# Edge-network products and scoring steps of a graph network in a new order on TensorE and ScalarE

## The edit

In the sort, the attributes are turned into a bank of their own (`xin`), which also takes the first layer; the second and third layer go to one of two banks (`xout`). `fc2` of group g and the turning of group g+1 stand in the first pair, `fc3` of group g and `fc1` of group g+1 in the third. The records of a group are weighted at that group's end, all but the first one-hots of the next group are made after the first pair and the rest at the head of the group, and SyncE loads the attributes a group earlier, with a semaphore of their own. In scoring there are two banks each for the turned one-hots and the turned messages, the destination rows have two banks in place of four, ScalarE copies the query half of them to SBUF (`qs`), and the steps of all engines stand at new distances. `skewed` takes a number of leading turns to unroll (`peel`). The diff, cut to its core:

```diff
-        xps = [ps(f"xps{u}", [P, 512]) for u in range(2)]
+        xin = ps("xin", [P, 512])
+        xout = [ps(f"xout{u}", [P, 512]) for u in range(2)]
...
+                def step(i, his, first, last):
                     for u in range(2):
                         g = i * 2 + u
-                        if after is not None:
-                            sp.wait_ge(s_pick, (after * 2 + u + 1) * PAIRS + LOOKS)
-                        for k in range(2):
-                            at = krow[k, 0:1, 0:1]
-                            sp.dma_start(rowb[:, u, k, :, :].rearrange("p t e -> p (t e)"),
-                                         bass.AP(tensor=at.tensor, offset=at.offset + g * (SG * P), ap=[[0, P], [1, SG * P]])).then_inc(s_rb[u], 16)
-                        if after is not None:
-
-                            sp.wait_ge(s_xt, after * 2 + u + 1)
-                            sp.wait_ge(s_p16, after * 2 + u + 1)
-                        for lo, hi in ((0, 112), (112, rows_hi)):
-                            for buf, view in ((ea, ea_v), (ea16, ea16_v)):
-                                sp.dma_start(buf[lo:hi, u, :, :], view(lo, hi, g)).then_inc(s_ea[u], 16)
-                        if after is not None:
-
-                            sp.wait_ge(s_sc[u], (after + 1) * 2 * SG * 16)
+
+                        sp.wait_ge(s_xt, g + 2)
+                        load_attr(NG - 2 if last and u == 1 else g + 3, 1 - u, his[u])
+                        sp.wait_ge(s_pick, (g + 1) * PAIRS + LOOKS)
+                        load_rows(g + 2, u)
+                        sp.wait_ge(s_p16, g + 1)
+                        load_attr16(g + 2, u, his[0])
+
+                        if not (first and u == 0):
+                            sp.wait_ge(s_sc[1 - u], (i + u) * (2 * SG * 16))
                             sp.sem_inc(s_free, 1)
...
                 def weights(g, u):
-                    v = 1 - u
                     dve.wait_ge(s_m3, g + 1)
-                    nc.vector.tensor_tensor(rec[:, v, :, 0:C], xps[v][:, :].rearrange("p (t c) -> p t c", c=C),
+                    nc.vector.tensor_tensor(rec[:, u, :, 0:C], xout[u][:, :].rearrange("p (t c) -> p t c", c=C),
                                             bcast(w1[:, bass.ds(g * SG, SG)], 2, [P, SG, C]), ALU.mult).then_inc(s_rec, 1)
...
+                        for part in range(HALF0):
+                            onehots(g + 1, 1 - u, part)
+                        dve.wait_ge(s_e16[u], (i + 1) * 32)
...
-                            for part in (2 * c, 2 * c + 1):
-                                if part < NK:
+                            if c == 0:
+                                for part in range(HALF0, NK):
                                     onehots(g + 1, 1 - u, part)
-                            if c == 1:
-                                weights(g, u)
+                        weights(g, u)
                         dve.wait_ge(s_pick, (g + 1) * PAIRS + LOOKS)
                         nc.vector.tensor_tensor(pos[:, u, :, :], cnt[:, u, :, :], sel[:, u, :, :], ALU.add).then_inc(s_pos, 1)
-                weights(NG, NG % 2)
...
-                        pool.wait_ge(s_rec, g + 4)
+                        pool.wait_ge(s_rec, g + 3)
...
+                def take_attr(g):
+                    act.wait_ge(s_xt, g + 1)
+                    nc.scalar.copy(eaT[:, :], xin[:, :]).then_inc(s_xc, 1)
+
+                def first_layer(g):
+                    act.wait_ge(s_m1, g + 1)
+                    nc.scalar.activation(h1[:, :], xin[:, :], ACT.Silu, bias=bb[:, 0:1]).then_inc(s_h1, 1)
                 turn_copy(0, 0)
                 keycols(0, 0)
 
                 act.wait_ge(s_kc, 1)
                 nc.scalar.activation(warm[:, :], keycol[:, 0, 0, 0:1], ACT.Silu)
+                take_attr(0)
+                first_layer(0)
                 with act.Fori(0, NG // 2) as i:
                     for u in range(2):
                         g = i * 2 + u
                         v = 1 - u
-                        act.wait_ge(s_xt, g + 1)
-                        nc.scalar.copy(eaT[:, :], xps[u][:, :]).then_inc(s_xc, 1)
-                        act.wait_ge(s_m1, g + 1)
-                        nc.scalar.activation(h1[:, :], xps[u][:, :], ACT.Silu, bias=bb[:, 0:1]).then_inc(s_h1, 1)
+                        act.wait_ge(s_m2, g + 1)
+                        nc.scalar.activation(h2[:, :], xout[u][:, :], ACT.Silu, bias=bb[:, 1:2]).then_inc(s_h2, 1)
+                        take_attr(g + 1)
 
                         act.wait_ge(s_pick, g * PAIRS + LOOKS)
                         keycols(g + 1, v)
                         turn_copy(g + 1, v)
-                        act.wait_ge(s_m2, g + 1)
-                        nc.scalar.activation(h2[:, :], xps[u][:, :], ACT.Silu, bias=bb[:, 1:2]).then_inc(s_h2, 1)
+                        first_layer(g + 1)
...
+                def turn_attr(i, v):
+
+                    pe.wait_ge(s_ea[v], (i + 1) * 32)
+                    for q in range(SG // 2):
+                        m = nc.tensor.transpose(xin[:, q * P:(q + 1) * P],
+                                                ea[:, v, 2 * q:2 * q + 2, :].rearrange("p t c -> p (t c)"), K.ident[:, :])
+                    m.then_inc(s_xt, 1)
+
+                def first_layer(g):
+                    pe.wait_ge(s_xc, g + 1)
+                    nc.tensor.matmul(xin[:, :], w1d[:, :], eaT[:, :], start=True, stop=True).then_inc(s_m1, 1)
...
-                                pe.wait_ge(s_ea[u], (i + 1) * 64)
-                                pe.wait_ge(s_rec, g + 2)
-                                for q in range(SG // 2):
-                                    m = nc.tensor.transpose(xps[u][:, q * P:(q + 1) * P],
-                                                            ea[:, u, 2 * q:2 * q + 2, :].rearrange("p t c -> p (t c)"), K.ident[:, :])
-                                m.then_inc(s_xt, 1)
+                                pe.wait_ge(s_h1, g + 1)
+                                pe.wait_ge(s_rec, g + 1)
+                                nc.tensor.matmul(xout[u][:, :], w2d[:, :], h1[:, :], start=True, stop=True).then_inc(s_m2, 1)
+                                turn_attr(i + u, v)
                             if c == 1:
                                 pe.wait_ge(s_one, (g + 1) * NK + 2)
                                 turn(g + 1, v)
-                                pe.wait_ge(s_xc, g + 1)
-                                nc.tensor.matmul(xps[u][:, :], w1d[:, :], eaT[:, :], start=True, stop=True).then_inc(s_m1, 1)
                             if c == 2:
-                                pe.wait_ge(s_h1, g + 1)
-                                nc.tensor.matmul(xps[u][:, :], w2d[:, :], h1[:, :], start=True, stop=True).then_inc(s_m2, 1)
-                            if c == 3:
                                 pe.wait_ge(s_h2, g + 1)
-                                nc.tensor.matmul(xps[u][:, :], K.ones[0:1, :], b3[0:1, :], start=True, stop=False)
+                                nc.tensor.matmul(xout[u][:, :], K.ones[0:1, :], b3[0:1, :], start=True, stop=False)
                                 for q in range(SG // 2):
-                                    m = nc.tensor.matmul(xps[u][:, q * P:(q + 1) * P], h2[:, q * P:(q + 1) * P], w3d[:, :],
+                                    m = nc.tensor.matmul(xout[u][:, q * P:(q + 1) * P], h2[:, q * P:(q + 1) * P], w3d[:, :],
                                                          start=False, stop=q == SG // 2 - 1)
                                 m.then_inc(s_m3, 1)
+                                first_layer(g + 1)
...
+        qs = sb("sc_q", [P, RING, G, C])
+        ot = [ps(f"sc_ot{u}", [P, 2 * G, P], BF16) for u in range(2)]
+        loc = [ps(f"sc_loc{u}", [P, G, P]) for u in range(2)]
+        tt = [ps(f"sc_tt{u}", [P, G * P]) for u in range(2)]
...
-                skewed(sp, n, [(3, load), (-2, store)])
+                skewed(sp, n, [(3, load), (-3, store)])
...
-                    nc.scalar.copy(ohT[:, u % 2, :, :], ot[:, :, :]).then_inc(s_ohT, 1)
+                    nc.scalar.copy(ohT[:, u % 2, :, :], ot[u % 2][:, 0:G, :]).then_inc(s_ohT, 1)
...
-                    nc.scalar.copy(tpT[0:C, u % 2, :], tt[0:C, :]).then_inc(s_tpT, 1)
+                    nc.scalar.copy(tpT[0:C, u % 2, :], tt[u % 2][0:C, :]).then_inc(s_tpT, 1)
...
-                skewed(act, n, [(3, ids), (2, copy_onehot), (-1, copy_kv), (0, copy_messages)])
+
+                def copy_q(i, u):
+                    g = i * RING + u
+                    act.wait_ge(s_loc, g + 1)
+                    wait(act, s_qk, g - RING + 1)
+                    nc.scalar.copy(qs[:, u, :, :], loc[u % 2][:, :, C:2 * C]).then_inc(s_q, 1)
+                skewed(act, n, [(1, copy_q), (-2, copy_kv), (0, copy_messages), (3, copy_onehot), (3, ids)], peel=2)
...
-                    wait(pe, s_ohT, g)
+                    wait(pe, s_ohT, g - 1)
...
-                    wait(pe, s_qk, g - RING + 1)
```

(107 more changed lines are left out.)

10 lines of the change are left out of this document (4 added, 6 removed).

## The computation

```python
h  = silu(edge_scalars @ W_fc1 + b_fc1)            # edge_attr_64, 200000 x 64
h  = silu(h @ W_fc2 + b_fc2)
w  = h @ W_fc3 + b_fc3
kv = msg_src[edge_src] + msg_dst[edge_dst]
tp = kv * edge_attr * w                            # edge_attr: one weight per edge
kv2 = (tp @ W_kv + b_kv)                           # 64 -> 128: k and v of 4 heads
alpha = einsum("ehd,ehd->eh", q[edge_dst], k)      # the score of each edge and head
```

## Baseline

| | before |
|---|---|
| median of 3 runs | 18235.65 us |
| the profiled execution, its own time | 18221.89 us |
| its span | 18220.2 us |
| TensorE / VectorE / ScalarE / GpSimd busy | 60% / 55% / 24% / 49% |
| sort, from 528 to 5580 us | 5052 us, mean granted clock 0.70 |
| scoring, from 6050 to 8940 us | 2890 us, mean granted clock 0.67 |

### Its profile

One profiled execution on the slowest core, in us unless ns is written; L12 is line 12 of the kernel. 1 busy time (PEld: TensorE's weight loads), 2 busy tenths in 40 slices (PEclk: granted clock), 3 DMA queues, 4 the chain that ended last, 5 costly groups with the idle time before them and its releaser, 6 DMA issues. The chain is left out here.

```text
span 18220.2 us, 324915 instructions
## 1 busy us (share of the span) xinstructions
PE 10937.8 (60%) x72618; PEld 8416.8 (46%) x72619; DVE 10051.8 (55%) x34887; ACT 4411.8 (24%) x12105; POOL 8943.4 (49%) x9494
## 2 busy tenths in 40 slices
PE   6555555555553666666497466664456774556886
PEld 5333333333332555555387344443235664335886
DVE  9555555555552233333386477775247553666787
ACT  0111111111110122222211144102420111545775
POOL 0466566655663455555677344554530443443443
PEclk9777666766675666666655556776566655556998
DMA  9622222222223222222432399875664889444655
GB/s 369 233 64 66 63 66 66 63 65 63 65 64 74 49 58 58 58 58 58 73 68 52 65 311 310 262 236 170 203 223 130 235 236 168 125 128 149 198 196 155
DMA packets 2203667, 2437.44 MB, mean 134 GB/s; under 512 B 1038593, under 2 KB 1838538, under 8 KB 2203506
## 3 DMA queue, kind: packets, MB, share of 16 engines
q1 hardware_dynamic: 1817174, 1665.89, 33.0%
q0 software_dynamic: 345088, 579.41, 10.4%
q10 hardware_dynamic: 41244, 190.45, 2.7%
HBM read 1589.15 MB, written 845.52 MB: 134 GB/s over the span
## 5 line engine op out<-in xcount | busy, mean ns | idle before, releaser
L565 POOL DMA_INDIRECT edges_by_dst<-rec,pos x1568 | 1524.9, 972 | 2011.7 <-DVE rec L500 1541.7
L988 POOL DMA_INDIRECT sc_rows<-src_table,sc_idx x1664 | 1582.1, 951 | 1422.2 <-DVE sc_tp L1086 770.4
L565 POOL DMA_INDIRECT edges_by_cell<-rec,pos x1568 | 1530.9, 976 | 528.5 <-issue 527.3
L1758 PE MATMUL ex_rows<-table,ex_oh 128*128 x6528 | 1127.3, 345 | 991.9 <-issue 292.1
L1038 PE MATMUL sc_loc<-dst_table,sc_ohT 128*128 x3328 | 760.4, 400 | 1093.3 <-ACT sc_ohT L1004 1033.2
L1758 PEld LDWEIGHTS ex_rows<-table,ex_oh 128*128 128x128 bf16 x6528 | 764.0, 132 | 1355.0 <-issue 1312.2
L529 DVE SCALAR_TENSOR_TENSOR junk<-rowb,keycol,earlier 128x128 f32<-128x128 f32 (+1 forms) x3136 | 1149.2, 415 | 168.0 <-issue 163.5
L1097 DVE TENSOR_TENSOR sc_qk<-sc_loc,sc_kv 128x256 f32<-128x256 f32 x416 | 176.7, 425 | 1917.0 <-ACT sc_kv L1017 1368.1
L1038 PEld LDWEIGHTS sc_loc<-dst_table,sc_ohT 128*128 128x128 f32 x3328 | 654.7, 293 | 1232.6 <-issue 1232.5
L542 DVE SCALAR_TENSOR_TENSOR junk<-look,onehot 128x128 f32<-128x128 f32 x3136 | 738.4, 287 | 826.9 <-remote 480.0
L1851 PE MATMUL gs_part<-gs_rows,gs_oh 128*128 128x192 bf16 x6528 | 917.2, 292 | 432.7 <-DVE gs_oh L1822 214.1
(11 more groups left out here) (423 smaller groups left out, 28076.3 us busy)
## 6 DMA issues: line engine op xcount, KB each, us to landing
ex_keys<-src_key_rows SPq DMA_DIRECT2D x1632, 128.0 KB
gs_rows<-dst_rows_by_src SPq DMA_DIRECT2D x1088, 192.0 KB
rowb<-sort_key_rows SPq DMA_DIRECT2D x392, 512.0 KB
ex_keys<-dst_key_rows SPq DMA_DIRECT2D x1088, 128.0 KB
dst_rows_by_src<-patY ACTq DMA_DIRECT2D x1, 104448.0 KB
rows_by_src<-ex_stage SPq DMA_DIRECT2D x544, 192.0 KB
scored_dst_rows_by_src<-patZ ACTq DMA_DIRECT2D x1, 70720.0 KB
turned_rows_by_src<-ex_stage SPq DMA_DIRECT2D x544, 128.0 KB
```

What stands on the lines that cost most here:

```text
L565: nc.gpsimd.indirect_dma_start(out=out, out_offset=bass.IndirectOffsetOnAxis(ap=pos[:, u, k, j:j + 1], axis=0), in_=row, in_offset=None).t ...
L988: nc.gpsimd.indirect_dma_start(out=rows[:, u, j, :], out_offset=None, in_=tabS, in_offset=bass.IndirectOffsetOnAxis(ap=idx[:, u, j:j + 1], ...
L1758: m = nc.tensor.matmul(rows[k][u % deep][r // 2][:, r % 2, 0:W], oh[k][:, u % deep, r * P:(r + 1) * P], t3[:, bass.ds(held[k][u], 1), :].r ...
```

## Measured

Faster: a run takes 1.6% less time than it did.

The changed kernel takes 17941.68 us (median of 4 runs, 17935.85 to 17958.23) beside 18231.22 us before: 290 us less, a ratio of 0.9843 with a 95% interval of 0.9826 to 0.9860. The kernel is shorter by 1.6%, which is clear of the noise, but that is a quarter of the 1105 us that were forecast, and outside the range.

What follows compares the result with a forecast made beforehand. GpSimd's indirect transfers were taken as the nearest limit of sort and scoring, with waiting above it. Recovering 60% of 1015 us and 65% of 762 us, 610 + 495 = 1105 us, gave 17130 us, range 16500 to 17850.

Steps and rivals of the forecast that it cites:

- the 1105 us that were forecast: Whole kernel: expected gain, 610 us from the sort plus 495 us from scoring, giving 17130 us.
- GpSimd's indirect transfers are the nearest limit: Sort and scoring: GpSimd's transfers bound both; without its waits they would take about 4040 and 2130 us.
- Those waits come from hops between TensorE and ScalarE: Both stages: GpSimd's waits, about 1015 us in the sort and 761.8 us in scoring, stem from these hops.
- In scoring it stands 761.8 us before buffers that VectorE has not consumed: Scoring: GpSimd's wait was put down to VectorE; 65% of it was to be won back.
- Two quarters between producer and consumer: Sort: every hop gets this spacing, in place of three hops in consecutive quarters; 610 us expected.
- 60% of the sort's wait: Sort: share of GpSimd's 1015 us wait that the change was to win back, 610 us.
- The shares of 60% and 65%: Assumed recoverable parts of GpSimd's waits: 60% of the sort's 1015 us, 65% of scoring's 762 us.
- Scoring's 495 us: Scoring: expected gain, 65% of 762 us, from letting each copy lag one step more, with a second bank.
- is off the path: Scoring: ScalarE's added copy of 128x256 values per group costs nothing, as ScalarE is busy 684 of 2890 us.
- The way to the other side: Both stages: late releases belong to the hand-over itself, denser work lowers TensorE's clock; about 18400 us, slower given 0.09.

## Afterwards

### Why the prediction missed by a factor of four

The main cause of the measured outcome: the time above GpSimd's own work in these stages is not made by how close the round trips between TensorE and ScalarE stand, but by its indirect DMAs: while they are issued, TensorE's results, and in the sort VectorE's too, are released microseconds late. Spacing the trips hides a little of that and leaves the cause. With the four gathers of a scoring group exchanged for plain DMAs of the same bytes, from the same engine through the same queue, the changed kernel's scoring went from 2751 to 1448 us, and none of ScalarE's 1664 copies of TensorE's results started over 1.5 us late, where 272 had (1254 us in all). That is shown for scoring; for the sort only a smaller number of scatters was tried, and it took 3051 us with half of them in place of 4944 us.

- "GpSimd's indirect transfers are the nearest limit": half right. Its issue time (16 x 1.26 = 20.2 us of 25.9 us in the sort, 4 x 1.25 = 5.0 us of 6.9 us in scoring) is a bound, but not what costs most. With GpSimd kept busy for the same time by one gather and three fills a group, the changed kernel's scoring took 5.27 us a group; with four gathers it took 6.61 us.
- "Those waits come from hops between TensorE and ScalarE": this step failed. It took the waits (GpSimd idle 903.8 us before late records, ScalarE 1493.9 us before one product) for the price of hops in series, where they were late releases. In the sort the lateness changed sides: VectorE's steps that started over 1.5 us late after TensorE's products fell from 1257 to 226 us, but TensorE's late lookup products rose from 1 to 162 of 784, and VectorE's idle time before instructions that wait for nothing from 517 to 1147 us. So GpSimd's wait in the sort went only from 20.1% of the window to 19.0%.
- "In scoring it stands 761.8 us before buffers that VectorE has not consumed": the profile's row says so, but the order of the steps does not bear it out. A gather also waits for ScalarE's indices, and these came last in all the long waits. ScalarE writes them behind the copy of the turned one-hot, which was late; in the kernel after they still stand last in its chain, behind four copies of TensorE's results in place of three, and GpSimd's idle time before the gathers went only from 882 to 694 us.
- Two quarters between producer and consumer were to win back 60% of the sort's wait: the mechanism is right, the size isn't. It gave 127 us of the forecast 610 us in the sort, and 243 us when half the scatters were left out. ScalarE's second layer now starts 6.8 us late in the median and up to 20.7 us late, more than the two quarters that were put in the way can always hide (25.2 us a group, 6.3 us a quarter), and the counter and lookup products still trade with VectorE in every quarter. The shares of 60% and 65% in the sum came from no row.
- Scoring's 495 us: it gave 135 us in the trace. The new order helps only against late hand-overs; with three of four gathers left out the old order took 1393 us and the new one 1426 us (at a granted clock of 1.00 and 0.90, and what sets the clock apart was not tried).
- That the copy added on ScalarE "is off the path": by its length, yes; ScalarE is busy 841 of 2744 us. By its wait, no: it is one more step that waits for TensorE's release, ahead of the indices, and it started over 1.5 us late 105 times, 675 us in all, the most of the four copies. What the kernel would take without it was not tried.
- The way to the other side named the late releases that are "merely waited for elsewhere". That half came true: 1404.4 us before one copy became 510.3, 293.5 and 127.7 us before three. Its other half, a lower clock, was small: 0.70 to 0.67 in the sort, 0.67 to 0.69 in scoring, so the kernel did not get slower.

The sum should have taken the late releases as a cost of their own. By the trace of before, two facts were to be had: ScalarE's "remote" waits ended well after the product's end with ScalarE idle (205 copies of the turned one-hot, 986 us in all), and GpSimd went on issuing at its own pace beside them.

What stays open: why an indirect DMA does this and a plain one doesn't. The exchange changed the instruction (0.94 against 0.53 us) and the addresses (scattered against fixed) together; indirect DMAs with addresses in order were not tried. For the scatters of the sort only their number was changed, not their kind. Why VectorE's results are late in the sort and not in scoring is open too.

### What to carry to other kernels

Before spacing a round trip out, see whether its consumer starts right after the producer's end; if it is idle for microseconds more, and several results are then released together, look for what they have in common, here an engine that issues indirect DMAs without a pause. Then the number of indirect DMAs is what to cut: here each one cost its issue time and also slowed the chains beside it. Count lost records before counting late ones: with three of four gathers left out, 196 updates looked late and 196 records were lost, while no copy was late. Where a step waits for two things, check the profile's name for the wait against the order in the kernel. And the idle time of the engine nearest to its limit is no measure of what a reordering gains, as it may wait for a chain that this engine itself holds up.

### What the runs showed of the hardware

- While GpSimd issues indirect DMAs back to back, 61 to 67% of TensorE's semaphore updates in the sort stand over 1.5 us after the matmul's end (lost records included); 4 us after it has stopped, none of 337 before and none of 230 after. In scoring of the changed kernel, copies of TensorE's results that started over 1.5 us late were 272 of 1664 with four gathers a group, and none with one, with one and three fills, or with plain DMAs from SyncE or GpSimd. In the kernel before, from 13500 to 14000 us, where GpSimd issues no DMA, none of 570 updates is late.
- Records of semaphore updates are lost beside indirect DMAs: of some 1500 to 1600 of TensorE in scoring, 317 in the kernel before, 145 after, 196 with one gather a group, none with plain DMAs.
- In scoring the steps that wait for VectorE's results started within 0.3 us of being ready, while ScalarE's copies of TensorE's results came up to 11.4 us late.
- The instructions themselves don't get longer: in the changed kernel VectorE's lookup step has a median of 285 ns with all scatters and with half of them. The Trainium skill (SBUF — State Buffer, "Who interferes with whom") has "DMA never contends with a compute engine." The durations here agree with it. Freedom from delay does not follow: beside indirect DMAs VectorE's instructions started on the 0.70 us grid and TensorE's results were released late.
- One DMA of 128 rows of 256 bytes takes GpSimd 0.94 us as a gather and 0.53 us as a plain copy. The software queue's packets and bytes are the same.
- TensorE's granted clock was higher where the stage was shorter: 0.69 in scoring with four gathers a group and 0.90 with one in the changed kernel, 0.67 and 1.00, the full 2.4 GHz, in the kernel before, where the same products kept TensorE busy 1763 of 2879 us with four and 1131.63 of 1393 us with one.
